# Attention-times-values in split precision: column-packed fp32 matmuls become full-width fp32r triples in a gated cross-attention and FFN kernel

## The chip, the core and the metric

The kernel runs on one core of a Trainium2 chip. The metric is device time in microseconds (us) of one execution, as the median of several. The engines are named as the profile names them: PE is the matrix engine (PEld its weight loads), DVE the vector engine, ACT the scalar engine, POOL the GpSimd engine, SP the engine that issues most transfers.

## The reference

```python
x = x + tanh(g_xattn) * xattn(layernorm(x), ctx, ctx)     # grouped-query cross-attention
x = x + tanh(g_ffn)   * ffn(layernorm(x))                 # silu(x Wg^T) * (x Wu^T), then Wd^T

q = (queries @ Wq); k = (keys @ Wk); v = (values @ Wv)    # 32 query heads, 8 key/value heads, head size 32
attn = softmax(q k^T / sqrt(32))
out  = attn v                                             # the product that the change touches
return out @ Wo
```

There are 16 batch entries of 128 tokens and 128 context rows, width 1024, all in fp32. The FFN has 2752 hidden columns.

## The kernel before

**Two phases.** The first does attention for four batch entries at a time (a group, g = 0 to 3, 512 tokens), the second does the FFN for half of the tokens at a time. The change touches the first phase only.

**Split precision.** A product of fp32 matrices is mostly made from fp32r operands: a matrix is kept as a high part (the value rounded to fp32r by an ACT copy) and a low part (the value minus the high part, by DVE's `minus`). `three` (lines 1591 to 1595) then issues three matmuls: high by high, high by low, low by high. The projections, the scores (L1634, L1635) and the output product (`o_part`) all work so. Two things do not: transposes, and the product of probabilities and values.

**The softmax loop of a group.** A unit n (32 in a group) is one batch entry with four query heads that belong to four key/value heads. On PE the step n is: `scores(n)` into PSUM bank n % 3; two eighths of a query projection (`q_part`, six matmuls, n < 22) or, from n = 22 to 29, one `o_part` (three matmuls); `transpose_p(n - 3)`, four transposes of normalised probabilities into PSUM bank 3 + n % 2; and at even n from 6, `weigh_values(m)` for the pair m = (n - 6) / 2 of units, into bank 5. From n = 22 the transposes stand ahead of the `o_part`. There are 16 pairs in a group, 64 in all. The loop on ACT has per step `exps(n)` (four exponentials with their sums), at odd n from 7 `o_out` (the high part of a pair's output), every fourth step `q_out` (two copies), and some splits of weights (`COL_STEP`, `ROW_STEP`). The loop on DVE has `row_max(n)`, `invert(n - 1)`, `q_out`, splits, `o_out` (the low part) and, last in the step, `pt_out(n - 3)`: the transposed probabilities are copied from PSUM to `pt`. POOL multiplies each unit's exponentials by the inverted sums (L709). Each engine works its list in order and waits on semaphores: `transpose_p(n)` waits for `normed` (POOL) and for the `pt_out` of unit n - 2; `weigh_values(m)` waits for the `pt_out` of units 2m and 2m + 1 and for `o_lo` of pair m - 1, as both write bank 5; `scores(n)` waits for the exponentials of unit n - 3.

**`weigh_values` before.** For each of the four heads j one plain fp32 matmul: the stationary operand is a 128 x 32 slice of `vc` (context rows by head columns), the moving one is 128 x 256 of `pt`, and `tile_position=(0, HD * j)` sets it in the j-th 32 columns of the array, so that the four write different partitions of the same bank.

**Values.** `kv(G, b)` projects keys and values of a batch entry into PSUM bank b % 2. `kv_out` on ACT copies keys to `kn` and values to `vc` (fp32), and `kv(G, b + 2)` waits for that.

Of the kernel before, what the change touches and what calls it, by code (L numbers as in the profile page):

```python
# [97 lines left out]
def gated_cross_attention_ffn(nc, x, ctx_t, wc, wr, wf, wm, wd, g_xattn, g_ffn, x1d, hs, ws, out):  # L98

    with ExitStack() as ctx:  # L100
# [18 lines left out]
        x1 = at("x1", [P, NB, D], F32, o_x1)  # L119
        pt = at("pt", [P, 2, 4, 2 * P], F32, o_x1)  # L120
        kc_h = at("kc_h", [P, 2, TOK], F32R, o_kc)
        kc_l = at("kc_l", [P, 2, TOK], F32R, o_kc + 4096)
        vc = at("vc", [P, NB, 2 * P], F32, o_vc)
        pb = at("pb", [P, 4, HALF], F32, o_pb)
# [13 lines left out]
        ct_l = at("ct_l", [P, 2, K8, P], F32R, o_kb + 8192)  # L138
        ct_raw = at("ct_raw", [P, 2, K8 * P], F32, o_vp)

        end = [o_small]
# [73 lines left out]
        def sem(name):  # L215
            return ctx.enter_context(nc.semaphore(name))
# [19 lines left out]
        q_hi, q_lo = sem("q_hi"), sem("q_lo")  # L236
        pt_ready = sem("pt_ready")
        o_hi, o_lo = sem("o_hi"), sem("o_lo")
        v_ready = sem("v_ready")
        k_hi, k_lo = sem("k_hi"), sem("k_lo")  # L240
# [13 lines left out]
        tg_ready = sem("tg_ready")  # L254
        kb_zero = sem("kb_zero")
        kb_first = sem("kb_first")
        kb_in = [sem(f"kb_in{c}") for c in range(2)]
        maxed = sem("maxed")
        exped = sem("exped")
# [421 lines left out]
        def _(pool):  # L681
# [6 lines left out]
            pool.wait_ge(consts, 1)  # L688

            def rsqrt1(G, t, calls):  # L690

                pool.wait_ge(mv1_ready, G * NB + (t + 1))
                pool.sem_inc(passed, 1)
                nc.gpsimd.tensor_scalar(ve[:, t:t + 1], mv[:, t, 1:2], EPS, None, ALU.add).then_inc(ve_ready, 1)
                pool.wait_ge(ve_ready, calls)
                nc.gpsimd.tensor_tensor(rstd[:, t:t + 1], ve[:, t:t + 1], mhalf[:, :], ALU.pow).then_inc(rs1, 1)

            def body(g, last):

                pool.wait_ge(kv_done, g * NB + NB)  # L700
                pool.sem_inc(passed, 1)
                nc.gpsimd.memset(kb_h[:, :, :].bitcast(F32), 0.0)
                nc.gpsimd.memset(kb_l[:, :, :].bitcast(F32), 0.0).then_inc(kb_zero, 1)
                for n in range(UNITS):

                    pool.wait_ge(inverted, g * UNITS + (n + 1))
                    p = pb[:, n % 4, :].rearrange("p (j k) -> p j k", j=4)
                    r = bass.AP(rinv, (n % 4) * 4, [[16, P], [1, 4], [0, P]])
                    nc.gpsimd.tensor_tensor(p, p, r, ALU.mult).then_inc(normed, 1)  # L709
                if not last:  # L710
                    for t in range(NB):
                        rsqrt1(g + 1, t, g * NB + (NB + t + 1))
# [146 lines left out]
        def _(act):  # L859
# [22 lines left out]
            def kv_out(G, b):  # L882
                act.wait_ge(kv_done, G * NB + (b + 1))
                if b >= 2:
                    act.wait_ge(kt_done, G * NB + (b - 1))
                copy(kn[:, b % 2, :], ps[:, b % 2, 0:2 * P]).then_inc(k_nat, 1)
                copy(vc[:, b, :], ps[:, b % 2, 2 * P:4 * P]).then_inc(v_ready, 1)

# [11 lines left out]
            def q_out(g, i):  # L900
                act.wait_ge(wc_used, g * NQ + (i + 1))
                copy(qo_h[0:H2, i, :], ps[0:H2, q_bank(i), :], SCALE)
                copy(qo_l[H2:P, i, :], ps[H2:P, q_bank(i), :], SCALE).then_inc(q_hi, 1)

            def exps(g, n):
# [15 lines left out]
            def body(g, last):  # L921
# [6 lines left out]
                for n in range(STEPS + 1):  # L928
                    if n >= 7 and n % 2 == 1:
                        o_out(g, (n - 7) // 2)  # L930
                    if n < UNITS:
                        exps(g, n)
# [225 lines left out]
        def _(dve):  # L1158
# [14 lines left out]
            def split_ct(G, b):  # L1173
                dve.wait_ge(ct_hi, G * NB + (b + 1))
                minus(ct_l[:, b % 2, :, :], ct_raw[:, b % 2, :].rearrange("p (k m) -> p k m", k=K8),
                      ct_h[:, b % 2, :, :]).then_inc(ct_lo, 1)

            def k_out(G, b):
                dve.wait_ge(k_hi, G * NB + (b + 1))
# [39 lines left out]
            def pt_out(g, n):  # L1219
                m, gi = n // 2, n % 2  # L1220
                dve.wait_ge(pt_done, g * UNITS + (n + 1))
                if m >= 2:
                    dve.wait_ge(pv_done, g * PAIRS + (m - 1))
                nc.vector.tensor_copy(pt[:, m % 2, :, gi * P:(gi + 1) * P],  # L1224
                     ps[:, 3 + n % 2, :].rearrange("p (j q) -> p j q", j=4)).then_inc(pt_ready, 1)

# [66 lines left out]
            def body(g, last):  # L1293
# [46 lines left out]
                if not last:  # L1340
# [5 lines left out]
                    normalise1(G, 2, next_x(2))  # L1346
                    normalise1(G, 3, next_x(3))
                    split_ct(G, 2)
                    split_wc(G, 0)
                    split_ct(G, 3)  # L1350
                    k_out(G, 0)
                    xt_out(G, 0)
                    xt_out(G, 1)
                    split_wc(G, 1)
                    k_out(G, 1)
                    xt_out(G, 2)
                    xt_out(G, 3)
                    k_out(G, 2)
                    split_wc(G, 2)
# [157 lines left out]
            first_stats(1)  # L1517
            normalise1(0, 0, x1[:, 0, :])
            normalise1(0, 1, x1[:, 1, :])
            split_ct(0, 2)  # L1520
            first_stats(2)
            first_stats(3)
            normalise1(0, 2, x1[:, 2, :])
            dve.wait_ge(tg_ready, 1)
            normalise1(0, 3, x1[:, 3, :])
            split_ct(0, 3)
            k_out(0, 0)
            xt_out(0, 0)
            k_out(0, 1)
            xt_out(0, 1)  # L1530
            split_wc(0, 0)
            xt_out(0, 2)
            xt_out(0, 3)
            split_wc(0, 1)
            k_out(0, 2)
            split_wc(0, 2)
# [53 lines left out]
        def _(pe):  # L1590
# [23 lines left out]
            def scores(g, n):  # L1614
# [10 lines left out]
                if n == 1:  # L1625
                    pe.wait_ge(v_ready, g * NB + NB)
                elif n == 2:
                    pe.wait_ge(k_lo, g * NB + NB)
# [9 lines left out]
            def transpose_p(g, n):  # L1638
                pe.wait_ge(normed, g * UNITS + (n + 1))
                if n >= 2:  # L1640
                    pe.wait_ge(pt_ready, g * UNITS + (n - 1))
                for j in range(4):
# [3 lines left out]
            def weigh_values(g, m):  # L1646
                pe.wait_ge(pt_ready, g * UNITS + (2 * m + 2))
                if m >= 1:
                    pe.wait_ge(o_lo, g * PAIRS + m)
                k, b = m // NB, m % NB  # L1650
                for j in range(4):
                    head = slice(HD * j, HD * j + HD)
                    ins = pe.matmul(ps[head, 5, 0:2 * P], vc[:, b, k // 2 * P + HD * j:k // 2 * P + HD * j + HD],  # L1653
                                    pt[:, m % 2, j, :], start=True, stop=True, tile_position=(0, HD * j))
                ins.then_inc(pv_done, 1)
# [6 lines left out]
            def kv(G, b, ks=range(K8)):  # L1662
                if ks[-1] == K8 - 1:
                    pe.wait_ge(ct_lo, G * NB + (b + 1))
                if b >= 2:
                    pe.wait_ge(v_ready, G * NB + (b - 1))
                for k in ks:
# [25 lines left out]
            def body(g, last):  # L1693
                pe.wait_ge(xt1_lo, g * 8 + 8)
                pe.wait_ge(v_ready, g * NB + NB - 1)
                q_tile(g, 0, range(K8))
# [287 lines left out]
```

## Time and profile before

| | |
|---|---|
| Median of 3 executions | 1922.43 us (1920.96 to 1923.87) |
| The profiled execution | 1922.43 us |
| Its span in the trace | 1920.6 us |
| Busy: PE, PEld | 1895.6 us (99%), 1550.0 us (81%) |
| Busy: DVE, POOL, ACT | 1246.0 us (65%), 854.3 us (44%), 825.6 us (43%) |
| First phase | to about 620 us of the span |

The span is cut by the profile into 40 slices, and PE's busy tenths are 9 in all but the first. A matmul's row in a timeline has a start and a duration, and durations overlap since matmuls are pipelined: what a matmul costs is the distance from its start to the next one's. A group's softmax loop takes about 84 us in the trace.

### The profile page before, as it was taken

How to read it: one execution, taken by the hardware profiler on the slowest of the kernel's cores; microseconds unless marked ns; L12 is line 12 of the kernel's file. 1: busy time of each engine (PE TensorE's matmuls, PEld its weight loads, DVE VectorE, ACT ScalarE, POOL GpSimd, SP SyncE). 2: the span in 40 equal slices, each digit the busy share in tenths (PEclk: the TensorE clock that was granted, in tenths of full speed). 3: DMA queues.
4: the chain of work that ended last, by engine and by line, in shares of the span. 5: the costliest groups of instructions: out<-in, count | busy, mean ns of one | idle time of the engine just before them, and what ended most of it. 6: DMA issues, size and time to landing. Idle time of an engine off the chain costs nothing.

```text
span 1920.6 us, 27413 instructions
## 1 busy us (share of the span) xinstructions
PE 1895.6 (99%) x9312; PEld 1550.0 (81%) x9312; DVE 1246.0 (65%) x1750; ACT 825.6 (43%) x1981; POOL 854.3 (44%) x632
## 2 busy tenths in 40 slices
PE   7999999999999999999999999999999999999999
PEld 6878878877877888888888788888888888887887
DVE  7878787787787865555554567765555555545565
ACT  4763682684485533333332344443333333333333
POOL 1330340241144588888888311115665766630000
PEclk9999999999999999999999999999999999999999
DMA  5335316225325243545445776652332233257665
GB/s 209 86 118 183 98 49 252 97 72 199 127 61 198 110 159 135 182 159 179 148 169 208 269 233 215 237 187 91 110 109 89 102 110 108 88 193 256 219 221 184
DMA packets 125948, 298.78 MB, mean 156 GB/s; under 512 B 12704, under 2 KB 21920, under 8 KB 120480
## 3 DMA queue, kind: packets, MB, share of 16 engines
q1 hardware_dynamic: 125568, 297.06, 45.3%
q8 instruction: 54, 0.88, 0.2%
q10 hardware_dynamic: 288, 0.52, 0.1%
q14 instruction: 38, 0.31, 0.1%
HBM read 221.25 MB, written 71.57 MB: 152 GB/s over the span
## 4 chain that ended last, share of the span: by engine, by line
PE 90%; DVE 4%; ACT 2%; DMA 2%; issue 1%; POOL 0%; SPq 0%; POOLq 0%; DVEq 0%; ACTq 0%
PE ps L1593 28%; PE ps L1595 27%; PE ps L1594 27%; PE ps L1643 2%; PE ps L1653 1%; PE ps L1634 1%; ACT pb L910 1%; PE ps L1635 1%; DMA xo<-x1d 1%; DVE nmx L1212 1%; PE ps L1689 1%; PE ps L1809 1%; DVE pt L1224 1%; PE ps L1798 0%; ACT wr_h L861 0%
## 5 line engine op out<-in xcount | busy, mean ns | idle before, releaser
L1593 PE MATMUL ps<-xop_h,w_h 128*128 128x512 f32 x1208 | 471.8, 391 | 0.0
L1595 PE MATMUL ps<-xop_h,w_l 128*128 128x512 f32 x1208 | 470.1, 389 | 0.0
L1594 PE MATMUL ps<-xop_l,w_h 128*128 128x512 f32 x1208 | 470.0, 389 | 0.0
L1161 DVE TENSOR_TENSOR bl<-raw,bh 128x1024 fp32r<-128x1024 f32 x154 | 198.4, 1296 | 144.6 <-ACT bh L861 144.5
L1595 PEld LDWEIGHTS ps<-xop_h,w_l 128*128 128x128 f32 x1208 | 226.8, 188 | 47.3
L1593 PEld LDWEIGHTS ps<-xop_h,w_h 128*128 128x128 f32 x1208 | 226.8, 188 | 46.6 <-DVE cc L1405 0.3
L1594 PEld LDWEIGHTS ps<-xop_l,w_h 128*128 128x128 f32 x1208 | 226.9, 188 | 46.0
L861 ACT ACTIVATE bh<-raw 128x1024 fp32r<-128x1024 f32 x154 | 163.1, 1061 | 231.9 <-PE ps L1595 215.8
L1161 DVE TENSOR_TENSOR w_l<-fraw,w_h 128x512 fp32r<-128x512 f32 x130 | 135.7, 1044 | 185.8 <-ACT w_h L861 185.8
L1593 PE MATMUL ps<-bh 128*128 128x512 f32 x616 | 244.0, 396 | 6.3 <-DVE xo L1496 3.8
L1595 PE MATMUL ps<-bh,bl 128*128 128x512 f32 x616 | 240.7, 391 | 0.0
L1594 PE MATMUL ps<-bl,bh 128*128 128x512 f32 x616 | 240.5, 390 | 0.0
L709 POOL TENSOR_TENSOR pb<-pb,rinv 128x512 f32<-128x512 f32 x128 | 143.4, 1122 | 208.8 <-DVE rinv L1217 208.8
L861 ACT ACTIVATE w_h<-fs 128x512 fp32r<-128x512 f32 x168 | 105.9, 632 | 286.5 <-PE ps L1595 272.0
L910 ACT ACTIVATE pb<-ps,nmx 128x128 f32<-128x128 f32 x512 | 182.2, 377 | 55.8 <-DVE nmx L1212 55.2
L1161 DVE TENSOR_TENSOR w_l<-fs,w_h 128x512 fp32r<-128x512 f32 x168 | 172.7, 1029 | 7.0 <-ACT w_h L861 7.0
L1593 PEld LDWEIGHTS ps<-bh 128*128 128x128 f32 x616 | 116.0, 188 | 32.0 <-DVE xo L1496 4.7
L1595 PEld LDWEIGHTS ps<-bh,bl 128*128 128x128 f32 x616 | 116.0, 188 | 24.8
L1594 PEld LDWEIGHTS ps<-bl,bh 128*128 128x128 f32 x616 | 116.2, 189 | 23.1
L777 POOL TENSOR_TENSOR hb<-hb,cc 128x512 f32<-128x512 f32 x42 | 54.3, 1292 | 170.3 <-ACT hb L1035 164.4
L910 ACT ACTIVATION_READ_ACCUMULATOR pb<-ps,nmx 128x1 f32 x512 | 110.1, 215 | 0.0
L1593 PE MATMUL ps<-wr_h,qo_h 128*128 128x512 f32 x256 | 104.5, 408 | 0.0
(156 smaller groups left out, 3421.1 us busy)
## 6 DMA issues: line engine op xcount, KB each, us to landing
fraw<-in_wf SPq DMA_DIRECT2D x42, 1024.0 KB, 5.1
raw<-hs SPq DMA_DIRECT2D x154, 256.0 KB, 3.1
hs<-hsum SPq DMA_DIRECT2D x22, 1280.0 KB, 5.7
raw<-ws SPq DMA_DIRECT2D x110, 256.0 KB, 3.8
wc_raw<-in_wc SPq DMA_DIRECT2D x44, 512.0 KB, 4.5
dw<-in_wd SPq DMA_DIRECT2D x11, 1024.0 KB, 7.7
hs<-hb SPq DMA_DIRECT2D x44, 256.0 KB, 2.0
raw<-in_wd SPq DMA_DIRECT2D x44, 256.0 KB, 3.6
```

Of the source, the lines that this page charges most:

```text
L709: nc.gpsimd.tensor_tensor(p, p, r, ALU.mult).then_inc(normed, 1)
L777: nc.gpsimd.tensor_tensor(h[:, 1, :], h[:, 1, :], cc[:, 1, :], ALU.mult).then_inc(h_ready, 1)
L861: return nc.scalar.activation(out, in_, ACT.Copy, scale=scale)
L910: ins = nc.scalar.activation(pb[:, n % 4, j * P:(j + 1) * P], ps[:, n % 3, j * P:(j + 1) * P], ACT.Exp, bias=nmx[:, n % 4, j:j + 1], accum ...
L1161: return nc.vector.tensor_tensor(out, whole, hi.bitcast(F32), ALU.subtract)
L1212: nc.vector.tensor_reduce(nmx[:, n % 4, :], ps[:, n % 3, :].rearrange("p (j k) -> p j k", j=4), AX_X, ALU.max, negate=True).then_inc(maxed, 1)
L1224: nc.vector.tensor_copy(pt[:, m % 2, :, gi * P:(gi + 1) * P], ps[:, 3 + n % 2, :].rearrange("p (j q) -> p j q", j=4)).then_inc(pt_ready, 1)
L1593: pe.matmul(out, w_hi_, m_h, start=first, stop=False, skip_group_check=goes_on)
L1594: pe.matmul(out, w_hi_, m_l, start=False, stop=False, skip_group_check=goes_on)
L1595: return pe.matmul(out, w_lo_, m_h, start=False, stop=last, skip_group_check=goes_on)
L1634: pe.matmul(ps[:, n % 3, cols], q[:, iq, toks], kb_h[:, b, cols], start=True, stop=False)
L1643: ins = pe.transpose(ps[:, 3 + n % 2, j * P:(j + 1) * P], pb[:, n % 4, j * P:(j + 1) * P], ident[:, :])
```

## The change

The product of probabilities and values takes split precision too. `pt` becomes `pt_h` and `pt_l`, `vc` becomes `vc_h` and `vc_l`. The values of a pair are laid out by POOL (`build_vp`) in zeroed 128 x 128 blocks, one for each head j, in which only the columns of head j are filled, so that four full-width products add up in one accumulation and each head's rows of the result get only its own product. `weigh_values` becomes four calls of `three`, 12 matmuls. ACT gets a `pt_out` that makes `pt_h`; DVE's `pt_out` makes `pt_l` from PSUM and `pt_h`; DVE gets a `v_out` for each batch entry.

```diff
-        pt = at("pt", [P, 2, 4, 2 * P], F32, o_x1)
+        pt_h = at("pt_h", [P, 2, 4, 2 * P], F32R, o_x1)
+        pt_l = at("pt_l", [P, 2, 4, 2 * P], F32R, o_x1 + 8192)
-        vc = at("vc", [P, NB, 2 * P], F32, o_vc)
+        vc_h = at("vc_h", [P, NB, 2 * P], F32R, o_vc)
+        vc_l = at("vc_l", [P, NB, 2 * P], F32R, o_vc + 4096)
...
+            def build_vp(m):
+                a, b = m // NB // 2, m % NB
+                for vp, vc in ((vp_h, vc_h), (vp_l, vc_l)):
+                    dst = bass.AP(vp, (m % 2) * 4 * P, [[8 * P, P], [P + HD, 4], [1, HD]])
+                    ins = nc.gpsimd.tensor_copy(dst, vc[:, b, a * P:(a + 1) * P].rearrange("p (j d) -> p j d", j=4).bitcast(F32))
+                ins.then_inc(vp_built, 1)
...
+                nc.gpsimd.memset(vp_h[:, :, :, :].bitcast(F32), 0.0)
+                nc.gpsimd.memset(vp_l[:, :, :, :].bitcast(F32), 0.0).then_inc(vp_zero, 1)
+                pool.wait_ge(vp_zero, g + 1)
+                pool.sem_inc(passed, 1)
+                pool.wait_ge(v_lo, g * NB + NB)
+                pool.sem_inc(passed, 1)
+                build_vp(0)
+                build_vp(1)
                 for n in range(UNITS):
...
                     nc.gpsimd.tensor_tensor(p, p, r, ALU.mult).then_inc(normed, 1)
+                    if n >= 5 and n % 2 == 1:
+                        m = (n - 5) // 2
+                        pool.wait_ge(pv_done, g * PAIRS + (m + 1))
+                        pool.sem_inc(passed, 1)
+                        build_vp(m + 2)
...
+            def pt_out(g, n):                        # on ACT
+                m, gi = n // 2, n % 2
+                act.wait_ge(pt_done, g * UNITS + (n + 1))
+                if m >= 2:
+                    act.wait_ge(pv_done, g * PAIRS + (m - 1))
+                copy(pt_h[:, m % 2, :, gi * P:(gi + 1) * P],
+                     ps[:, 3 + n % 2, :].rearrange("p (j q) -> p j q", j=4)).then_inc(pt_hi, 1)
...
                         o_out(g, (n - 7) // 2)
+                    if 3 <= n < UNITS + 3:
+                        pt_out(g, n - 3)
                     if n < UNITS:
                         exps(g, n)
...
+            def v_out(G, b):                         # on DVE
+                dve.wait_ge(v_hi, G * NB + (b + 1))
+                minus(vc_l[:, b, :], ps[:, b % 2, 2 * P:4 * P], vc_h[:, b, :]).then_inc(v_lo, 1)
...
             def pt_out(g, n):
                 m, gi = n // 2, n % 2
-                dve.wait_ge(pt_done, g * UNITS + (n + 1))
-                if m >= 2:
-                    dve.wait_ge(pv_done, g * PAIRS + (m - 1))
-                nc.vector.tensor_copy(pt[:, m % 2, :, gi * P:(gi + 1) * P],
-                     ps[:, 3 + n % 2, :].rearrange("p (j q) -> p j q", j=4)).then_inc(pt_ready, 1)
+                dve.wait_ge(pt_hi, g * UNITS + (n + 1))
+                where = (slice(None), m % 2, slice(None), slice(gi * P, (gi + 1) * P))
+                minus(pt_l[where], ps[:, 3 + n % 2, :].rearrange("p (j q) -> p j q", j=4), pt_h[where]).then_inc(pt_lo, 1)
...
             def weigh_values(g, m):
-                pe.wait_ge(pt_ready, g * UNITS + (2 * m + 2))
+                pe.wait_ge(pt_lo, g * UNITS + (2 * m + 2))
+                pe.wait_ge(vp_built, g * PAIRS + (m + 1))
                 if m >= 1:
                     pe.wait_ge(o_lo, g * PAIRS + m)
-                k, b = m // NB, m % NB
                 for j in range(4):
-                    head = slice(HD * j, HD * j + HD)
-                    ins = pe.matmul(ps[head, 5, 0:2 * P], vc[:, b, k // 2 * P + HD * j:k // 2 * P + HD * j + HD],
-                                    pt[:, m % 2, j, :], start=True, stop=True, tile_position=(0, HD * j))
+                    ins = three(ps[:, 5, 0:2 * P], vp_h[:, m % 2, j, :], vp_l[:, m % 2, j, :],
+                                pt_h[:, m % 2, j, :], pt_l[:, m % 2, j, :], j == 0, j == 3)
                 ins.then_inc(pv_done, 1)
```

The waits for `v_ready` become waits for `v_lo`. The calls of `v_out` stand in DVE's list between two groups, each ahead of a split of context or a `k_out`.

On PE, an even step of the loop before: the transposes, the pair's product, the next scores.

```order
L1643 MATMUL ps<-ident,pb 128x128 x4
L1653 MATMUL ps<-pt,vc 32x256 x4
L1634 MATMUL ps<-kb_h,qo_h 128x256
L1635 MATMUL ps<-kb_l,qo_h 128x256
L1634 MATMUL ps<-kb_h,qo_l 128x256
L1635 MATMUL ps<-kb_l,qo_l 128x256
```

The same place now, from the transposes (here L1690) to the first scores (L1681).

```order
L1690 MATMUL ps<-ident,pb 128x128 x4
L1640 MATMUL ps<-pt_h,vp_h 128x256
L1641 MATMUL ps<-pt_l,vp_h 128x256
L1642 MATMUL ps<-pt_h,vp_l 128x256
L1640 MATMUL ps<-pt_h,vp_h 128x256
L1641 MATMUL ps<-pt_l,vp_h 128x256
L1642 MATMUL ps<-pt_h,vp_l 128x256
L1640 MATMUL ps<-pt_h,vp_h 128x256
L1641 MATMUL ps<-pt_l,vp_h 128x256
L1642 MATMUL ps<-pt_h,vp_l 128x256
L1640 MATMUL ps<-pt_h,vp_h 128x256
L1641 MATMUL ps<-pt_l,vp_h 128x256
L1642 MATMUL ps<-pt_h,vp_l 128x256
L1681 MATMUL ps<-kb_h,qo_h 128x256
```

Four packed matmuls have become twelve of full width; nothing else has moved on PE.

On ACT, four steps of the loop before (qo 64x512 is `q_out`, qo 128x2x128 is `o_out`, pb are the exponentials).

```order
L910 ACTIVATE pb,sums<-ps,nmx 128x128 x4
L861 ACTIVATE wc_h<-wc_raw 128x1024
L910 ACTIVATE pb,sums<-ps,nmx 128x128 x4
L861 ACTIVATE qo_h<-ps 64x512
L861 ACTIVATE qo_l<-ps 64x512
L861 ACTIVATE qo_h<-ps 128x2x128
L910 ACTIVATE pb,sums<-ps,nmx 128x128 x8
```

And the same four steps now.

```order
L888 ACTIVATE pt_h<-ps 128x4x128
L945 ACTIVATE pb,sums<-ps,nmx 128x128 x4
L888 ACTIVATE wc_h<-wc_raw 128x1024
L888 ACTIVATE pt_h<-ps 128x4x128
L945 ACTIVATE pb,sums<-ps,nmx 128x128 x4
L888 ACTIVATE qo_h<-ps 64x512
L888 ACTIVATE qo_l<-ps 64x512
L888 ACTIVATE qo_h<-ps 128x2x128
L888 ACTIVATE pt_h<-ps 128x4x128
L945 ACTIVATE pb,sums<-ps,nmx 128x128 x4
L888 ACTIVATE pt_h<-ps 128x4x128
L945 ACTIVATE pb,sums<-ps,nmx 128x128 x4
```

Ahead of each unit's exponentials now stands a copy of the probabilities of the unit three before.

## Rows read from the trace of the kernel before

**Rows 1.** The page: the span, and the clock granted to PE in 40 slices.

```profile
span 1920.6 us, 27413 instructions
...
PEclk9999999999999999999999999999999999999999
```

**Rows 2.** Windows, the softmax loops of groups 0 and 1: stretch, length, busy by engine.

```profile
52.03:137.00 84.97, 83.29 (x566) 64.42 (x565) 72.19 (x133) 66.23 (x293) 34.28 (x32) 1.00 0.27 79
209.49:293.45 83.96, 83.12 (x565) 64.28 (x563) 70.30 (x133) 66.25 (x292) 36.39 (x32) 1.00 0.26 79
```

**Rows 3.** Timeline of PE, two steps: start, duration, what, [idle before].

```profile
232.26 0.60 PE L1643 MATMUL ps<-ident,pb 128*128 128x128 f32 x4
232.61 0.36 PE L1634 MATMUL ps<-kb_h,qo_h 128*128 128x256 f32 x1
232.81 0.28 PE L1635 MATMUL ps<-kb_l,qo_h 128*128 128x256 f32 x1
...
233.16 0.40 PE L1593 MATMUL ps<-xt_h,wc_h 128*128 128x512 f32 x1
...
234.56 0.60 PE L1643 MATMUL ps<-ident,pb 128*128 128x128 f32 x4
235.09 0.64 PE L1653 MATMUL ps<-pt,vc 128*32 128x256 f32 x8
235.66 0.39 PE L1634 MATMUL ps<-kb_h,qo_h 128*128 128x256 f32 x1
235.88 0.28 PE L1635 MATMUL ps<-kb_l,qo_h 128*128 128x256 f32 x1
...
236.24 0.39 PE L1593 MATMUL ps<-xt_h,wc_h 128*128 128x512 f32 x1
```

**Rows 4.** Line 1653, the pair's product: count, duration in ns, first and last start.

```profile
L1653 PE MATMUL ps<-pt,vc x512: 376/379/404, 66.9 to 606.4; 128*32 128x256 f32 x171
```

**Rows 5.** Timeline of PE, the pair's product at step 24, groups 0 and 1.

```profile
114.31 0.64 PE L1653 MATMUL ps<-pt,vc 128*32 128x256 f32 x8 [1.24 <-DVE qo_l L1161]
```

```profile
270.92 0.64 PE L1653 MATMUL ps<-pt,vc 128*32 128x256 f32 x8 [0.39 <-DVE qo_l L1161]
```

**Rows 6.** Timeline of ACT, steps 21 to 23 of group 0.

```profile
107.76 1.11 ACT L861 ACTIVATE wr_h<-wr_raw 128x1024 fp32r<-128x1024 f32 x1
...
108.75 0.37 ACT L910 ACTIVATE pb<-ps,nmx 128x128 f32<-128x128 f32 x1
...
110.14 0.59 ACT L861 ACTIVATE qo_h<-ps 64x512 fp32r<-64x512 f32 x1
...
111.36 0.39 ACT L861 ACTIVATE qo_h<-ps 128x256 fp32r<-128x256 f32 x1
```

**Rows 7.** Timeline of DVE, the end of step 23 of group 0.

```profile
112.32 0.68 DVE L1193 SCALAR_TENSOR_TENSOR qo_h<-ps,qo_h 64x512 fp32r<-64x512 f32 x1
113.01 0.69 DVE L1193 SCALAR_TENSOR_TENSOR qo_l<-ps,qo_l 64x512 fp32r<-64x512 f32 x1
113.74 0.42 DVE L1161 TENSOR_TENSOR qo_l<-ps,qo_h 128x256 fp32r<-128x256 f32 x1
```

**Rows 8.** Timeline of ACT between groups 0 and 1: four copies of 128 x 512 from PSUM.

```profile
182.45 2.08 ACT L861 ACTIVATE xt_h<-ps 128x512 fp32r<-128x512 f32 x4
```

**Rows 9.** Groups of instructions, first 560 us: shape, count | busy us, mean ns | idle before.

```profile
L709 POOL TENSOR_TENSOR pb<-pb,rinv 128x512 f32<-128x512 f32 x110 | 122.6, 1116 | 188.6 <-DVE rinv L1217 188.6
...
L1224 DVE COPY pt<-ps 128x512 f32<-128x512 f32 x107 | 72.2, 675 | 5.5 <-PE ps L1643 5.4
...
L1161 DVE TENSOR_TENSOR xt_l<-ps,xt_h 128x512 fp32r<-128x512 f32 x32 | 19.9, 680 | 0.3
...
L702 POOL MEMSET kb_h<- 128x2048 f32 x4 | 7.3, 1815 | 62.5 <-PE ps L1595 62.5
L694 POOL TENSOR_SCALAR ve<-mv 128x1 f32<-128x1 f32 x16 | 7.1, 442 | 149.9 <-DVE mv L1240 149.9
L1161 DVE TENSOR_TENSOR kc_l<-ps,kc_h 128x256 fp32r<-128x256 f32 x16 | 6.8, 423 | 21.6 <-ACT kc_h L861 21.5
```

More of the change, by code:

```diff
@@ L139, in gated_cross_attention_ffn @@
         ct_raw = at("ct_raw", [P, 2, K8 * P], F32, o_vp)
+        vp_h = at("vp_h", [P, 2, 4, P], F32R, o_vp)
+        vp_l = at("vp_l", [P, 2, 4, P], F32R, o_vp + 4096)
         end = [o_small]
@@ L236, in gated_cross_attention_ffn @@
         q_hi, q_lo = sem("q_hi"), sem("q_lo")
-        pt_ready = sem("pt_ready")
+        pt_hi, pt_lo = sem("pt_hi"), sem("pt_lo")
         o_hi, o_lo = sem("o_hi"), sem("o_lo")
-        v_ready = sem("v_ready")
+        v_hi, v_lo = sem("v_hi"), sem("v_lo")
         k_hi, k_lo = sem("k_hi"), sem("k_lo")
@@ L255, in gated_cross_attention_ffn @@
         kb_zero = sem("kb_zero")
+        vp_zero = sem("vp_zero")
         kb_first = sem("kb_first")
         kb_in = [sem(f"kb_in{c}") for c in range(2)]
+        vp_built = sem("vp_built")
         maxed = sem("maxed")
@@ L886, in kv_out @@
                 copy(kn[:, b % 2, :], ps[:, b % 2, 0:2 * P]).then_inc(k_nat, 1)
-                copy(vc[:, b, :], ps[:, b % 2, 2 * P:4 * P]).then_inc(v_ready, 1)
+                copy(vc_h[:, b, :], ps[:, b % 2, 2 * P:4 * P]).then_inc(v_hi, 1)
             def kt_out(G, b):
@@ L1347, in body @@
                     normalise1(G, 3, next_x(3))
+                    v_out(G, 0)
                     split_ct(G, 2)
                     split_wc(G, 0)
+                    v_out(G, 1)
                     split_ct(G, 3)
@@ L1354, in body @@
                     split_wc(G, 1)
+                    v_out(G, 2)
                     k_out(G, 1)
@@ L1357, in body @@
                     xt_out(G, 3)
+                    v_out(G, 3)
                     k_out(G, 2)
@@ L1518, in _ @@
             normalise1(0, 0, x1[:, 0, :])
+            v_out(0, 0)
             normalise1(0, 1, x1[:, 1, :])
@@ L1524, in _ @@
             dve.wait_ge(tg_ready, 1)
+            v_out(0, 1)
             normalise1(0, 3, x1[:, 3, :])
@@ L1528, in _ @@
             xt_out(0, 0)
+            v_out(0, 2)
             k_out(0, 1)
@@ L1534, in _ @@
             split_wc(0, 1)
+            v_out(0, 3)
             k_out(0, 2)
@@ L1625, in scores @@
                 if n == 1:
-                    pe.wait_ge(v_ready, g * NB + NB)
+                    pe.wait_ge(v_lo, g * NB + NB)
                 elif n == 2:
@@ L1640, in transpose_p @@
                 if n >= 2:
-                    pe.wait_ge(pt_ready, g * UNITS + (n - 1))
+                    pe.wait_ge(pt_lo, g * UNITS + (n - 1))
                 for j in range(4):
@@ L1665, in kv @@
                 if b >= 2:
-                    pe.wait_ge(v_ready, G * NB + (b - 1))
+                    pe.wait_ge(v_lo, G * NB + (b - 1))
                 for k in ks:
@@ L1694, in body @@
                 pe.wait_ge(xt1_lo, g * 8 + 8)
-                pe.wait_ge(v_ready, g * NB + NB - 1)
+                pe.wait_ge(v_lo, g * NB + NB - 1)
                 q_tile(g, 0, range(K8))
```

## The prediction, as it was put on record before the changed kernel ran

> **What bounds the kernel now.** I read first the page's head and its clock row, since a PE that is busy 99% of the time sets the end only if its busy time is work and not waiting: the granted clock is 9 tenths or more in every slice, so all durations are those of 2.4 GHz [rows 1]. Then the windows of the first phase, as the change touches nothing else. A softmax loop takes 84.97 us in group 0 and 83.96 in group 1, of which PE is busy all but 1.7 and 0.8; DVE is busy 72 and 70, ACT 66, POOL 34 to 36 [rows 2]. Then PE's timeline in that loop, read by starts: every matmul starts a fixed distance behind the one before, with hardly a gap [rows 3]. So PE's list sets the length of the loop, and whatever is added to that list is paid in full. DVE and ACT have room, 12 and 18 us a loop, but their work hangs in the same ring of waits, so their room has to be looked at step by step.
>
> **PE: the pair's product, before.** Two neighbouring steps differ only by it [rows 3]. Without it, from the transposes at 232.26 to the first projection matmul behind the scores at 233.16: 0.90 us. With it, 234.56 to 236.24: 1.68 us. So a pair's product costs 0.78 us, everything in: 0.57 us from its first matmul to the scores (235.09 to 235.66), some 0.18 ahead of it (the transposes hold 0.53 in place of 0.35) and 0.03 behind. It happens 64 times: 512 rows, eight to a pair [rows 4]. Each of the eight lasts 379 ns, and all eight together 0.64 us, so the four heads plainly run side by side.
>
> **PE: after.** The new 12 matmuls are fp32r, 128 x 128 stationary and 256 columns moving, the shape of the score matmuls. From the second score matmul at 232.81 to the end of that run at 233.16 three of them take 0.35 us, 0.117 each [rows 3]. The first behind the transposes takes 0.20, but that is a cost of following a transpose: today the scores pay it, after the change the product pays it and the scores no longer do. So a pair costs 12 x 0.117 = 1.40 us where it cost 0.78: +0.62, and over 64 pairs +40 us. Bounds: if the entry gap of 0.18 and the 0.03 stay on top, +0.83, which is +53 us; if nobody pays the 0.08 behind the transposes any more, +0.54, which is +35 us. I take +40, as the score rows have the same shape, type and weight load.
>
> At this place two rules pull apart. The trace has 0.57 us for the four fp32 heads [rows 3]. The Trainium skill, FP8 and Floating Point Precision, TensorE Precision Notes, says that true fp32 takes four passes through the array: 4 heads x 4 passes are 16 passes of 256 columns against 12 now, so that by the count of passes alone the change would save a quarter of this product. Its TensorEngine Tiling (Array Packing), Overview and Key Properties, says that 128 x 32 tiles work in parallel, up to four times, and that a change of tiling mode drains the engine; by that rule the packed product costs four passes plus the drain and the change loses the packing. The rows bear out the second, in the eight overlapping records and in the 0.18 us ahead of them; the sum goes by the rows.
>
> **ACT: 128 new copies.** `pt_out` on ACT is a 128 x 512 copy from PSUM; four of them in a row take 2.08 us, so 0.52 each [rows 8], 32 in a loop 17 us. It also waits: in step n it waits for the transposes of step n, which stand at the end of PE's step, before `exps(n)` may start. So exponentials begin about 2.3 us into the step and not 0.7. Does anything ask for them sooner? `scores(n + 3)` does and `transpose_p(n)` in step n + 3, three steps or 7 to 9 us later. `exps` take 1.39 us (108.75 to 110.14), `q_out` 1.2, `o_out` 0.3, a split about 1.0 [rows 6]. In the stretch with `q_part` four steps of ACT hold 4 x (1.39 + 0.52) + 1.2 + 2 x 0.3 + 1.0 = 10.4 us. A step of PE without the product is the 0.90 from above and six projection matmuls in 1.40 (233.16 to 234.56), 2.3 us [rows 3]; four steps are 4 x 2.3 + 2 x 0.78 = 10.8 now and 4 x 2.3 + 2 x 1.40 = 12.0 after the change. ACT fits with 1.6 us in hand. In steps 22 to 29 a step has three such matmuls, 0.90 + 0.70 = 1.6 us, so two of them grow from 4.0 to 4.6 us; ACT's two are 2 x 1.91 + 0.3 = 4.1: it fits, with little. Over the loop ACT goes to 66 + 17 = 83 us [rows 2] of some 95.
>
> Where it shows is step 24. There the pair's product already waits for `o_lo`, 1.24 us in group 0 and 0.39 in group 1 [rows 5], because DVE does `q_out` first (112.32 to 113.74) and then `o_out` [rows 7]. I followed ACT's list from the start of step 21 (time 0) with the durations above: copy of unit 18 from 2.3 (its transposes), exponentials to 4.3, row split to 5.2, copy to 5.8, exponentials to 7.2, `q_out` to 8.4, `o_out` to 8.7. DVE's `q_out` then starts at 8.4 and ends at 9.8, its `o_out` at 10.2, PE can go on at 10.3. PE on its own would be there after 2.3 + 3.0 + 1.6 + 1.6 = 8.5. The wait becomes 1.8 us, 0.6 more in group 0 and 1.4 more in each of the three others (I take group 1's row for them): +4.8 us. In the other steps the same reckoning leaves 0.2 us or more to spare; if each `q_out` step lost 0.5, six a loop, that would be +12, and I keep this for the range.
>
> **DVE.** Its `pt_out` changes from a copy to a subtraction of the same size: 675 ns to 680 [rows 9], nothing. `v_out` is a 128 x 256 subtraction from PSUM like `kc_l`, 423 ns, 16 of them, 7 us of DVE, between the groups, where DVE stands waiting for ACT and PE (`kc_l` alone has 21.6 us of idle ahead of it [rows 9]). I count 0; without cover it would be 7.
>
> **POOL.** New per loop: two memsets of half of `kb_h`'s 1815 ns [rows 9], 1.8 us, at the end of the projections, where two query tiles of PE (11 us) still lie ahead; and 32 small copies. A copy of 128 elements is not in the trace: between 0.44 us (`ve`, one element) and 1.12 us (`pb`, 512 elements, two inputs) [rows 9]; I take 0.5, nearer to the small one. Two a pair, behind a wait for the product that last read the buffer; that buffer is wanted four PE steps later, some 9 us. POOL has 2 x 1.12 + 1.0 = 3.2 us of work in two steps of 4.6 or more. But POOL stands in that wait, and behind it is the multiplication of the next unit, whose exponentials are done at about the same time; that costs it up to 1 us, out of about 3. I count 0. With copies as dear as `pb` POOL's two steps hold 4.5 us of work, and where PE's two take 4.6 (five pairs a loop, 20 in all) up to 0.7 us might be lost each time: +14.
>
> **Sum.** +40 + 4.8 = +45, on the profiled execution's 1922.43 (span 1920.6 and 1.8 around it), which is also the median of the runs: 1967 us. Its own range is 1956 to 1982.
>
> **Rivals.**
> (a) *ACT becomes what sets the loop.* For it: the ring exponentials, transposes, copy, subtraction, product now goes through ACT twice, in order, and ACT's room in steps 22 to 29 is half a microsecond in two steps. Against it: three steps of distance. If 0.3 us were lost at each of the 128 units: +38 on top, 2005 us.
> (b) *POOL is late.* The dear copies and the wait ahead of the next multiplication make `transpose_p` wait: +14 on top, 1981 us; it lies at the edge of the forecast's range.
> (c) *Less than priced:* the lower bound of the pair, +35, and the old waits (1.24 + 3 x 0.39 = 2.4 [rows 5]) swallowed by the slower PE in place of grown: 1955 us, and 1950 with a few tenths won in each tail.
> (d) *The other side: faster.* The 0.57 us would be only the part of the packed product that shows, the rest being paid inside the scores and projections behind it. Each of its records lasts 379 ns against the 280 of a score matmul [rows 3, 4]; if each held the array for two runs of 0.117, the eight would be 1.87 us against 1.40 now, 0.47 saved, 30 us over 64 pairs: 1892 us. It decides if the stream behind a product runs slower than elsewhere; but the scores behind it take 0.58 (235.66 to 236.24) against 0.55 (232.61 to 233.16), so nothing is hidden there [rows 3]. The Trainium skill's four passes (the page on FP8 and Floating Point Precision, named above) would come out this way.
>
> **How the numbers follow.** The forecast has 70%, (a) 13%, (b) 6%, (c) 7%, (d) 3%, and 1% for no change because the loop proves to have hidden room. Leaving out (d) and most of (a), the range is 1953 to 1990. A difference over 0.2% (3.8 us) counts as one: slower 0.96, same 0.01, faster 0.03.
>
> **What would show it.** In the changed profile the product's 12 matmuls should start 0.117 us apart, transposes hold 0.35 us ahead of them and the scores 0.47 behind; a loop should be 94 to 96 us long, with PE still busy but for 2 to 3 us; the product at step 24 should wait 1 to 2 us for `o_lo`; ACT busy in a loop 83 to 87 us, the FFN unchanged. A loop over 100 us with PE waiting for DVE or POOL in most steps would be (a) or (b); starts 0.14 or more apart would make the first term wrong.

## The result, and the profile after

The changed kernel takes 1975.36 us (median of 4, 1974.56 to 1978.11) against 1922.61 before: 53 us slower, a ratio of 1.0277 with a 95% interval of 1.026 to 1.0295. The forecast was 1967, its range 1953 to 1990. The profiled execution took 1973.73 us.

Page of the changed kernel: span, clock and the chain by engine.

```profile
span 1971.4 us, 28273 instructions
...
PEclk9999999999999999999999999999999999999999
...
PE 83%; DVE 6%; ACT 4%; DMA 3%; POOL 2%; issue 1%; SPq 0%; POOLq 0%; ACTq 0%; DVEq 0%
```

The span has grown by 50.8 us and the granted clock is as before [rows 1], so the clock took no part. The four softmax loops, from the first score to the matmul behind the last pair's product, are where it went: the stretch behind the last loop took 1313.8 us before and takes 1312.7 now. By starts of matmuls the loops took 84.80, 83.96, 83.96 and 84.01 us before and take 97.04, 96.84, 97.06 and 96.84 now, 51.0 us more. Windows of the changed kernel, two of its loops (length, then busy PE, PEld, DVE, ACT, POOL), beside [rows 2]:

```profile
53.26:150.30 97.04, 94.67 (x629) 84.94 (x628) 72.03 (x134) 81.58 (x324) 44.38 (x60) 1.00 0.25 75
222.86:319.70 96.84, 94.64 (x629) 84.92 (x628) 71.88 (x134) 81.59 (x324) 44.38 (x60) 1.00 0.24 75
```

PE's busy time grew by 11.5 us a loop, and what it stands idle grew too, to 2.4 and 2.2 us. ACT grew by 15 us. Between two loops nothing grew: from the end of loop 0 to the start of loop 1 is 72.66 us before and 72.56 now.

Timeline of PE in the changed kernel, one step with a pair's product, which answers to [rows 3]:

```profile
80.41 0.60 PE L1690 MATMUL ps<-ident,pb 128*128 128x128 f32 x4
80.76 0.36 PE L1640 MATMUL ps<-pt_h,vp_h 128*128 128x256 f32 x1
80.96 0.28 PE L1641 MATMUL ps<-pt_l,vp_h 128*128 128x256 f32 x1
81.08 0.28 PE L1642 MATMUL ps<-pt_h,vp_l 128*128 128x256 f32 x1
...
82.16 0.28 PE L1642 MATMUL ps<-pt_h,vp_l 128*128 128x256 f32 x1
82.28 0.28 PE L1681 MATMUL ps<-kb_h,qo_h 128*128 128x256 f32 x1
82.40 0.28 PE L1682 MATMUL ps<-kb_l,qo_h 128*128 128x256 f32 x1
...
82.76 0.40 PE L1640 MATMUL ps<-xt_h,wc_h 128*128 128x512 f32 x1
...
84.15 0.60 PE L1690 MATMUL ps<-ident,pb 128*128 128x128 f32 x4
```

From the transposes to the first matmul behind the scores is 2.35 us (80.41 to 82.76) where it was 1.68, and 0.90 without a product: the pair costs 1.45 us in place of 0.78. The twelve start 0.12 us apart, the first 0.20 before the second; the transposes ahead hold 0.35. Six projection matmuls end the step. Timeline of PE before, where they end behind a packed product (they start at 236.24 [rows 3]):

```profile
237.60 0.60 PE L1643 MATMUL ps<-ident,pb 128*128 128x128 f32 x4
```

They took 1.36 us there (236.24 to 237.60) and take 1.39 now (82.76 to 84.15). So a whole step with a product is 3.74 us where it was 3.04, 0.70 more.

The waits of the product, timeline of PE in the changed kernel at steps 8 and 24 of group 0:

```profile
74.73 0.36 PE L1640 MATMUL ps<-pt_h,vp_h 128*128 128x256 f32 x1 [0.48 <-DVE qo_l L1198]
...
122.88 0.36 PE L1640 MATMUL ps<-pt_h,vp_h 128*128 128x256 f32 x1 [1.41 <-DVE qo_l L1198]
```

The one at step 24 was 1.24 in group 0 and 0.39 in a later group [rows 5]; it is 1.41 in all four now. The one at step 8 is new. At step 32 the product waits 0.40 us in each group, where it waited 0.44. What stands ahead of the product at step 24, on ACT and DVE (same kernel):

```profile
119.64 0.61 ACT L888 ACTIVATE qo_h<-ps 64x512 fp32r<-64x512 f32 x1
...
120.87 0.38 ACT L888 ACTIVATE qo_h<-ps 128x256 fp32r<-128x256 f32 x1
120.88 0.69 DVE L1234 SCALAR_TENSOR_TENSOR qo_h<-ps,qo_h 64x512 fp32r<-64x512 f32 x1 [0.21 <-ACT qo_l L888]
...
122.30 0.42 DVE L1198 TENSOR_TENSOR qo_l<-ps,qo_h 128x256 fp32r<-128x256 f32 x1
```

ACT is late with `q_out` (119.64), DVE's `q_out` waits for it, and `o_out` (122.30), which the product needs, stands behind that. Before, DVE itself was late: it began `q_out` at 112.32, a microsecond after ACT had ended its own [rows 6, 7].

### The profile page after: what moved, and what is told of

It reads as the page before. It is cut to its first block, busy times and chain, and to the rows that moved or that the text cites. A ratio compares the mean times of both kernels' runs of the same rounds, so it can differ in the third digit from the quotient of the medians.

```text
span 1971.4 us, 28273 instructions
## 1 busy us (share of the span) xinstructions
PE 1942.0 (99%) x9568; PEld 1632.8 (83%) x9568; DVE 1257.7 (64%) x1766; ACT 887.0 (45%) x2109; POOL 898.5 (46%) x768
## 4 chain that ended last, share of the span: by engine, by line
PE 83%; DVE 6%; ACT 4%; DMA 3%; POOL 2%; issue 1%; SPq 0%; POOLq 0%; ACTq 0%; DVEq 0%
PE ps L1640 26%; PE ps L1642 26%; PE ps L1641 26%; ACT pb L945 2%; PE ps L1690 2%; PE ps L1682 1%; PE ps L1681 1%; DMA xo<-x1d 1%; DMA raw<-ws 1%; DVE qo_l L1234 1%; DVE qo_h L1234 1%; DVE wc_l L1198 1%; DVE kb_h L1248 1%; PE ps L1855 1%; ACT wc_h L888 1%
## 5 line engine op out<-in xcount | busy, mean ns | idle before, releaser
L731 POOL TENSOR_TENSOR pb<-pb,rinv 128x512 f32<-128x512 f32 x128 | 133.2, 1041 | 201.7 <-DVE rinv L1258 201.7
L945 ACT ACTIVATION_READ_ACCUMULATOR pb<-ps,nmx 128x1 f32 x512 | 117.5, 230 | 0.0
L1198 DVE TENSOR_TENSOR pt_l<-ps,pt_h 128x512 fp32r<-128x512 f32 x128 | 87.6, 684 | 29.7 <-ACT pt_h L888 29.1
```

Source lines behind the costliest of these rows:

```text
L945: ins = nc.scalar.activation(pb[:, n % 4, j * P:(j + 1) * P], ps[:, n % 3, j * P:(j + 1) * P], ACT.Exp, bias=nmx[:, n % 4, j:j + 1], accum ...
L1198: return nc.vector.tensor_tensor(out, whole, hi.bitcast(F32), ALU.subtract)
```

## The experiments

The loops' lengths below are the sum over the four groups, from starts in each profile. That number is 336.7 us in the kernel before and 387.8 in the changed one.

**product_only.** Only the twelve matmuls.

```diff
-                minus(pt_l[where], ps[:, 3 + n % 2, :]...).then_inc(pt_lo, 1)
+                nc.vector.tensor_copy(pt_h[where], ps[:, 3 + n % 2, :]...).then_inc(pt_lo, 1)   # waits as before the change
-                        build_vp(m + 2)
+                        pool.sem_inc(vp_built, 1)
-                    if 3 <= n < UNITS + 3:
-                        pt_out(g, n - 3)          # ACT
-            v_out(...)                            # all of them; ACT's copy of values signals v_lo
...                                               # pt_h and vc_h are read in place of pt_l and vc_l
```

> The kernel before with the changed kernel's 12 full-width matmuls a pair and nothing of the rest: DVE copies the transposed probabilities once as before, into an fp32r tile, ACT and DVE make no low parts, POOL builds the blocks once a group and not for each pair (so that the low parts and later pairs' values are left out of the product). Theory (the twelve cost 0.66 us a pair more in PE's list, 42 us, and the slower PE swallows the old waits for o_lo, 4 us): 1960 to 1965. Rival (most of the 53 us is made by the copies and builds, and the matmuls hide in waits): 1950 or less.

Measured: 1965.23 us (1964.54 to 1965.98), ratio 1.0221 (1.0204 to 1.0238), 43 us slower, the theory's number; loops 379.2. Windows of two loops, and the pair's product at steps 8 and 24 of group 0:

```profile
52.79:147.59 94.80, 94.31 (x629) 84.90 (x628) 70.72 (x134) 67.60 (x292) 37.35 (x32) 1.00 0.25 77
220.16:314.96 94.80, 94.31 (x629) 84.89 (x628) 70.70 (x134) 67.60 (x292) 37.35 (x32) 1.00 0.25 77
...
73.63 0.36 PE L1629 MATMUL ps<-pt_h,vp_h 128*128 128x256 f32 x1
...
120.19 0.36 PE L1629 MATMUL ps<-pt_h,vp_h 128*128 128x256 f32 x1
```

PE is busy all but 0.5 us, and the only wait of the product left is 0.40 us at step 32: the wait at step 24 is gone. So PE's own list is worth 43 us of the 53. The other 10 (8.6 in the loops of the two profiles) are lateness that the copies bring, and it arises at two steps only. Counted from the start of the loop, the product of step 8 comes at 20.84 us here (73.63 less 52.79) and at 21.47 in the changed kernel (74.73 less 53.26), 0.63 later; that of step 24 comes 2.22 later, and the loop ends 2.23 later. In between and behind, the difference stays within 0.03 us. Over the four groups step 8 costs 2.2 us and step 24 costs 6.3.

**support_only.** The kernel before with ACT's copy in its new place, DVE waiting for it.

```diff
+                    if 3 <= n < UNITS + 3:
+                        pt_out(g, n - 3)          # ACT, into a tile that nobody reads
                     if n < UNITS:
                         exps(g, n)
...
-                dve.wait_ge(pt_done, g * UNITS + (n + 1))
-                if m >= 2:
-                    dve.wait_ge(pv_done, g * PAIRS + (m - 1))
+                dve.wait_ge(pt_hi, g * UNITS + (n + 1))
                 nc.vector.tensor_copy(pt[...], ps[...]).then_inc(pt_ready, 1)
```

> The kernel before (packed fp32 product) with ACT's copy of every transposed unit ahead of its exponentials, and DVE's copy waiting for it; the ACT copy's output is read by nobody. Theory (PE sets the loop and the new work only lengthens the waits at two or three steps of a group): 1922 + 3 to 8 us. Rival (the added trip through ACT costs at every unit): +20 us or more.

Measured: 1947.46 us (1946.36 to 1950.53), ratio 1.013 (1.0111 to 1.0149), against 1921.52 for the kernel before measured beside it: 26 us, the rival's number. Loops 361.5, 24.8 more. Windows of the loop of group 1 and of a stretch near its end, and PE's timeline around that:

```profile
216.63:307.60 90.97, 85.26 (x565) 65.54 (x563) 71.28 (x133) 81.29 (x324) 34.22 (x32) 0.98 0.23 72
298.40:301.80 3.40, 3.40 (x13) 2.71 (x12) 2.56 (x5) 3.38 (x7) 1.04 (x1) 0.52 0.00 0
...
295.98 0.66 PE L1653 MATMUL ps<-ident,pb 128*128 128x128 f32 x4 [0.92 <-POOL pb L711]
297.36 0.64 PE L1663 MATMUL ps<-pt,vc 128*32 128x256 f32 x8 [0.72 <-DVE qo_l L1173]
...
299.31 0.63 PE L1604 MATMUL ps<-wr_l,qo_h 128*128 128x512 f32 x1
299.73 0.63 PE L1605 MATMUL ps<-wr_h,qo_l 128*128 128x512 f32 x1
```

PE is idle 4.7 to 5.7 us a loop. The loss does not lie at every unit, as the rival had it, but at a few: in group 1 the product waits for `o_lo` at steps 8, 12, 16, 20, 24, 30 and 32 (3.9 us in seven waits), the transposes at steps 24 and 32 wait for `pt` and for POOL. So the copies are not nearly hidden behind PE's old list.

A part of the 24.8 us is not waiting but a slower PE. Behind the waits of 0.92 and 0.72 us at step 32 the granted clock is 0.52 of full speed for a stretch, and matmuls of 512 columns start 0.42 us apart (299.31 to 299.73) in place of 0.23. Three of the four loops have one such stretch; PE is busy 85.3 to 85.4 us in these and 84.1 in the fourth, which has the same waits. By starts each stretch costs about 1.3 us, 4 us in all. The loops of the kernel before, of product_only and of the changed kernel have none.

The trip alone costs 26 us and the matmuls alone 43; together they cost 53 and not 69. So behind the longer list of PE 16 of the 26 are not paid: most of the waits are gone, and with them the low clock.

**high_only.** From the other side: all copies and builds, but a short product.

```diff
-                    ins = three(ps[:, 5, 0:2 * P], vp_h[...], vp_l[...], pt_h[...], pt_l[...], j == 0, j == 3)
+                    ins = pe.matmul(ps[:, 5, 0:2 * P], vp_h[...], pt_h[...], start=j == 0, stop=j == 3)
```

> The pair's product keeps only the high-by-high matmul of each head, 4 in place of 12; the low parts are left out of this product, all copies, subtractions and POOL builds stay. Theory (PE's list sets the loop, each full-width matmul of 256 columns costs 0.12 us): 8 fewer a pair, 0.96 us, 61 us over 64 pairs, so 1975 - 61 = 1914 us, plus what the waits grow when PE is faster: 1915 to 1925. Rival (ACT's added copies have become what sets the loop, about 83 us busy of 97): the loop hardly gets shorter than 90 us, so 1945 us or more.

Measured: 1946.66 us (1944.36 to 1947.98), ratio 1.0126 (1.0109 to 1.0143). The rival's number again, though not quite its reason: the loops (358.2, about 89.5 each) are not set by ACT's busy time (81.2 us in each of the first three). The waits for `o_lo` and `pt` are back as in support_only (in group 1 1.26 us at step 8, 0.56 at 12, 16 and 20, 1.42 at 24), and two of the four loops have a stretch at the low clock. Eight matmuls fewer a pair are 61 us of PE's list and bought 29.

**wide_fp32.** Full width without packing, in plain fp32.

```diff
-                    ins = three(ps[:, 5, 0:2 * P], vp_h[...], vp_l[...], pt_h[...], pt_l[...], j == 0, j == 3)
+                    ins = pe.matmul(ps[:, 5, 0:2 * P], vp_h[...].bitcast(F32), pt_h[...].bitcast(F32), start=j == 0, stop=j == 3)
```

> The pair's product is four plain fp32 matmuls on the full-width blocks, read from the high parts alone (low parts left out of this product). Theory (an fp32 matmul holds the array for four passes, and only the packing of four heads made it cheap before): 16 passes of 0.117 are 1.9 us a pair against 1.44 now, +28 us: 2003. Rival (plain fp32 costs what the packed records showed, 0.14 us a head, packing or not): 4 x 0.14 = 0.57 us, 0.87 less than now, 1920.

Measured: 1990.14 us (1989.17 to 1994.66), ratio 1.0348 (1.0331 to 1.0365), 15 us over the changed kernel where 28 were expected; loops 403.3. Timeline of PE:

```profile
252.99 0.60 PE L1690 MATMUL ps<-ident,pb 128*128 128x128 f32 x4
253.43 1.89 PE L1699 MATMUL ps<-pt_h,vp_h 128*128 128x256 f32 x8
254.97 0.47 PE L1681 MATMUL ps<-kb_h,qo_h 128*128 128x256 f32 x1
255.28 0.28 PE L1682 MATMUL ps<-kb_l,qo_h 128*128 128x256 f32 x1
```

Four fp32 matmuls, two records each, take 1.54 us (253.43 to 254.97), 0.385 us a matmul, 3.2 times an fp32r one of the same shape (0.12). The same four heads packed by columns took 0.57 [rows 3]. So packing was worth 2.7 times. The Trainium skill's four passes for true fp32 (FP8 and Floating Point Precision, TensorE Precision Notes) fit the order of the 0.385, which is somewhat less than four times 0.12. What the Trainium skill says of different tiles, that they can execute in parallel (TensorEngine Tiling (Array Packing), Key Properties), is what the 0.57 shows.

**o_first.** The changed kernel, DVE's list only.

```diff
+                    if n >= 7 and n % 2 == 1:
+                        o_out(g, (n - 7) // 2)
                     if n % 4 == 3 and n < UNITS - 8:
                         q_out(g, n // 4 + 2)
...                                               # o_out was here, behind q_out and the splits
```

> The changed kernel with DVE's o_out ahead of q_out and of the splits in each odd step. Theory (the waits at steps 8, 24 and 32 are o_lo standing behind q_out on DVE, 0.5 + 1.4 + 0.4 us a group): most of them go, 6 to 9 us less, 1967. Rival (those waits only hide the exponentials' own lateness, which comes up next): within 2 us of 1975.

Measured: 1968.88 us (1966.77 to 1970.26), ratio to the kernel before 1.0238 (1.022 to 1.0255), 6.5 us less than the changed kernel, as the theory had it. Loops 383.0. The wait at step 8 is gone, that at step 24 is 0.40; the one at step 32 is 0.50. That is the fastest form with the whole split product that was run, and it is still 46 us behind the kernel before.

**high_only_o_first.** The same on high_only.

> high_only (4 matmuls a pair, low parts left out of the product) with DVE's o_out ahead of q_out and the splits. high_only was at 1947 us, 25 over the kernel before, though its PE list is no longer than that one's. Theory (the 25 us are mostly the product waiting for o_lo behind q_out on DVE): the waits of 1.3, 0.6, 0.6, 0.6 and 1.4 us a loop go, 1925 to 1932. Rival (the 25 us are the exponentials begun late, because ACT's copy waits for the transposes ahead of them): 1940 or more.

Measured: 1951.32 us (1948.45 to 1953.89), ratio 1.0144 (1.0123 to 1.0166). No gain at all, and the loops are 6.5 us longer (364.7): the rival's number, but not by its reason. The wait has moved. Timeline of PE at step 8 of group 1, where the product alone had waited 1.26:

```profile
236.79 0.71 PE L1699 MATMUL ps<-pt_h,vp_h 128*128 128x256 f32 x4 [0.25 <-DVE qo_l L1198]
...
238.12 0.38 PE L1681 MATMUL ps<-kb_h,qo_h 128*128 128x256 f32 x1 [0.62 <-DVE qo_l L1234]
```

With `o_out` first `q_out` is late, and the scores, which need the next query tile, wait for it. So the same order of DVE gained 6.5 us behind PE's long list and nothing behind the short one.

**before_o_first.** The same on the kernel before.

> The kernel before with DVE's o_out ahead of q_out and the splits. Theory: its waits for o_lo (1.24 us in group 0, 0.39 in three groups at step 24, 0.44 in each at step 32) go: 2 to 4 us less, 1918 to 1920. Rival: the wait moves to q_lo or to the exponentials, no difference.

Measured: 1925.56 us (1922.73 to 1926.79, 10 runs), ratio 1.0009 (0.9999 to 1.0019): no gain, the rival. Loops 337.1 against 336.7: group 0 won 0.5 us and each of the others lost 0.25 to 0.3.

**support_only_late and after_both.** ACT's copy behind the exponentials; after_both also has the order of o_first on DVE.

```diff
-                    if 3 <= n < UNITS + 3:
-                        pt_out(g, n - 3)
                     if n < UNITS:
                         exps(g, n)
+                    if 3 <= n < UNITS + 3:
+                        pt_out(g, n - 3)
```

> support_only with ACT's copy of the transposed unit behind the step's exponentials in place of ahead of them. support_only was at 1947. Theory (the exponentials stand behind a copy that waits for the end of PE's step, and everything that follows them is late): 1925 to 1932. Rival (it is the copies' 0.5 us of ACT time each that counts, wherever they stand, or o_lo behind q_out on DVE): 1940 or more.

> The changed kernel with both: DVE's o_out ahead of q_out, and ACT's copy behind the exponentials. Theory (PE's own list has 42 us more than before, the other 11 of the 53 us are waits for things that come late): 1963 to 1966. Rival (some of the 11 is not waiting but longer matmul distances): 1969 as with o_out alone.

Measured: 2047.37 us (2045.81 to 2049.17), ratio 1.0647 (1.0628 to 1.0666), and 2050.63 us (2046.54 to 2054.66), ratio 1.0667 (1.0638 to 1.0695). Both theories had the sign wrong: the late copy costs 100 us on top of support_only's 26, and 82 on top of o_first. The two rivals, which expected no gain, did not expect this either. Timeline of support_only_late, steps 27 and 28 of group 1:

```profile
327.52 0.37 ACT L920 ACTIVATE pb<-ps,nmx 128x128 f32<-128x128 f32 x1
327.86 0.61 ACT L863 ACTIVATE pt_h<-ps 128x512 fp32r<-128x512 f32 x1
...
328.50 0.69 DVE L1234 COPY pt<-ps 128x512 f32<-128x512 f32 x1 [1.98 <-ACT pt_h L863]
329.11 0.68 DVE L1224 TENSOR_REDUCE nmx<-ps 128x4 f32<-128x512 f32 x1
...
329.82 0.37 ACT L920 ACTIVATE pb<-ps,nmx 128x128 f32<-128x128 f32 x1 [1.08 <-DVE nmx L1224]
...
331.21 0.61 ACT L863 ACTIVATE pt_h<-ps 128x512 fp32r<-128x512 f32 x1
...
331.85 0.69 DVE L1234 COPY pt<-ps 128x512 f32<-128x512 f32 x1 [1.67 <-ACT pt_h L863]
```

This is a closed ring of 3.35 us a unit (328.50 to 331.85): exponentials, ACT's copy, DVE's copy, `row_max` of the next unit, its exponentials. `row_max` needs nothing of the copy; it only stands behind it in DVE's list. The clock is not what makes it: the loops are about as long in after_both (115.5 to 116.6 us, granted clock 0.97 to 0.99) as here (114.9 to 115.0, granted clock 0.91 to 0.94).

**support_only_lag and after_lag.** DVE's `pt_out` one step later, behind `row_max` and `invert`, on top of the late copy.

```diff
                         invert(g, n - 1)
+                    if 4 <= n < UNITS + 4:
+                        pt_out(g, n - 4)
...
-                    if 3 <= n < UNITS + 3:
-                        pt_out(g, n - 3)
```

> support_only_late (2047 us) with DVE's pt_out one step later, behind row_max and invert of the step. Theory (the 100 us came from DVE's list: row_max of the next unit stood behind a pt_out that waits for ACT's copy, which waits for this unit's exponentials, so that exponentials, copy, pt_out and row_max of every unit ran one after the other): the ring is open, 1922 + 5 to 20 us. Rival (ACT's late copy itself holds PE's transposes): over 2000 still.

> The changed kernel with ACT's copy behind the exponentials and DVE's pt_out one step later behind row_max and invert. Theory (with the ring open only PE's list and o_lo behind q_out are left): 1965 to 1972. Rival (as after_both, 2050).

Measured: 1944.52 us (1943.03 to 1946.73), ratio 1.0111 (1.0094 to 1.0128), and 1975.0 us (1974.59 to 1979.36), ratio 1.0279 (1.0262 to 1.0296). The ring was what cost the 100 us: it is open and they are gone. But 22 of support_only's 26 us stay (2 more than the theory's upper end), and the changed kernel gains nothing (1965 to 1972 was expected). The waits have moved again: in after_lag the one of the product at step 8 is gone and the one at step 24 is 0.55, but near the end of the loop the transposes now wait 1.10 us for `pt_l`. So moving ACT's copy back, with DVE's a step later, only exchanges waits, and the loops stay at 388.1 against 387.8. As two things were moved at once, no run shows what the place of ACT's copy is worth by itself.

**no_rebuild.** POOL's part.

```diff
-                        pool.wait_ge(pv_done, g * PAIRS + (m + 1))
-                        build_vp(m + 2)
+                        pool.sem_inc(vp_built, 1)
```

> The changed kernel with POOL building only the first two pairs' blocks of a group; the later pairs use those values, so their own are left out, and POOL's wait for the product goes too. Theory (POOL's two copies, 0.83 us a pair, and its wait are hidden): within 1 us of 1975. Rival (POOL's part makes the multiplication of the next unit late): 4 us or more less.

Measured: 1974.68 us (1973.84 to 1978.91), ratio 1.0278 (1.0261 to 1.0295): nothing; loops 387.6. POOL's rebuilds and their wait are hidden.

## Why the prediction was right or wrong, point by point

**PE's list sets the loop: right.** product_only leaves PE idle 0.5 us of 94.8.

**The pair, +0.62 us: too low, and this is most of what the sum missed.** From the transposes to the projections behind the scores it is 1.45 against 0.78, +0.67, and over the whole step 3.74 against 3.04, +0.70, as the six projection matmuls behind a packed product took 1.36 us and now take 1.39. The distance is 0.12, not 0.117, and the entry of 0.08 went from the scores to the product as the working said; its comparison ended at the first projection matmul. Over 64 pairs +0.70 is 45 us, where +40 stood. product_only has +42.5 in its loops because the old waits are gone from it: PE stands idle 4.2 us in the four loops of the kernel before and 1.6 in those of product_only. The two rules of the Trainium skill came out as the rows had them: three fp32r matmuls of a head take 0.36 us, one fp32 matmul of full width 0.385, hardly more, while packing is worth 2.7 times.

**ACT's copies, +4.8 us: the place right, one of two steps left out.** The +4.8 is four waits of 1.8 us at step 24, 7.2, less the 2.4 of old waits. Set beside product_only, which no longer has the old waits, the copies cost 8.6 us: 6.3 at step 24 (1.6 a loop in place of 1.8) and 2.2 at step 8. The reckoning at step 24 was good: ACT late with `q_out`, DVE's `q_out` waiting for it, `o_out` behind. The wait at step 8 (0.48 us in group 0, 0.3 to 0.5 in the others, 0.45 to 0.65 over product_only by starts) was passed over with "0.2 us or more to spare". That room was reckoned from the steady part of the loop. At step 8 ACT has no room yet: it begins its first exponentials 1.9 us into the loop (55.18), has splits and `q_out` in its first steps, and is busy 6.96 of the 7 us from 66 to 73. A copy takes ACT 0.48 us from start to start (0.52 was taken), so a loop has 15.4 us more of ACT and not 17. DVE's subtraction takes 684 ns against 680. Groups of instructions of the changed kernel, first 560 us:

```profile
L1198 DVE TENSOR_TENSOR pt_l<-ps,pt_h 128x512 fp32r<-128x512 f32 x96 | 65.7, 684 | 21.4 <-ACT pt_h L888 21.0
L888 ACT ACTIVATE pt_h<-ps 128x512 fp32r<-128x512 f32 x96 | 59.6, 621 | 19.7 <-PE ps L1690 19.6
L701 POOL CAST vp_h<-vc_h 128x128 fp32r<-128x128 f32 x50 | 24.1, 482 | 8.8 <-PE ps L1642 7.8 <-POOL vp_l L719 1.1
L701 POOL CAST vp_l<-vc_l 128x128 fp32r<-128x128 f32 x50 | 17.7, 354 | 0.0
L1198 DVE TENSOR_TENSOR vc_l<-ps,vc_h 128x256 fp32r<-128x256 f32 x16 | 6.8, 423 | 22.1 <-ACT vc_h L888 22.0
```

**DVE's `v_out`: right.** 423 ns and 16 of them, and hidden as counted: they stand between the loops, and from the end of one loop to the start of the next is 72.56 us in the changed kernel and in product_only, which has none of them, and 72.66 in the kernel before.

**POOL: right.** 482 and 354 ns a copy, 0.84 a pair where 1.0 was taken, and no_rebuild shows them hidden.

**The rivals.** (a), ACT as what sets the loop, is false for this kernel: the copies cost 8.6 us in the loops, at two steps. Behind a short list of PE they cost 26, still at a few steps and not 0.3 us at each. (b) fell with no_rebuild. (c) fell with the pair, which cost more and not less; its other half, that the slower PE swallows the old waits, is what product_only shows. (d) fell with product_only: the twelve matmuls lose 43 us where they should have won 30.

**Sum.** The loops measured +51.0 us: 45 for the matmuls, 8.6 for the new lateness, less 2.6 for the old waits. The forecast was 40, 7.2 and 2.4, +45. So the range held, but two terms were too small, the pair by 5 us and step 8 by 2.2, and a third, step 24, was 0.9 too large. Of the signs named ahead, the loop came out at 96.8 to 97.1 us and not 94 to 96, and ACT at 81.6 and not 83 to 87; the others held.

## What to carry to other kernels

A change that loads the setting engine and adds a trip through others has two prices that do not add: here 43 and 26 us alone, 53 together. The trip must be priced against the new, longer list, and step by step from the start of the loop, not from its steady part alone. The price of an exchanged group of matmuls is read from the whole step, with the matmuls behind it. Added work run alone on the old kernel shows how much of it only the new list hides: 26 us of lateness, of which the changed kernel shows 10. Before moving an operation behind another one in one engine's list, follow what stands behind its consumer on the next engine: the 100 us ring went through a `row_max` that had nothing to do with the copy. And a product with 32-column operands, packed four abreast, can beat three fp32r products of full width even in plain fp32: here 0.78 us a pair against about 1.45.

## What the runs showed of the hardware that was not expected

A plain fp32 matmul of full width, 256 columns, took 0.385 us a piece in a run of four, 3.2 times an fp32r one (0.12) and not 4.

In three loops of support_only the granted clock fell to 0.5, that is from 2.4 to 1.2 GHz, behind two waits of PE of 0.92 and 0.72 us, or 0.74 and 1.42, and each time that cost about 1.3 us. In the fourth loop it stayed at 1.00 behind the same waits. What decides between the two no run shows.

The first loop began at 52.03 us in the profile before and at 53.26 after, and between 51.9 and 53.6 us in the profiles of the experiments, before_o_first with 53.27 among them, whose start is word for word that of the kernel before. In the profiles compared PE's first matmuls stand 0.43 us apart, twice the usual 0.23; the first to stand at the usual distance starts at 13.0 us in the profile before and at 15.6 in that after. The doubled distance is that of the stretch at clock 0.52 in support_only, but here the profile has a granted clock of 1.00. Where the usual distance comes late, the first loop begins late: at 12.9 us and a loop at 51.92 in wide_fp32, at 16.1 us and a loop at 53.58 in after_lag. So the scatter of about 1 us comes in the main from there and not from an edit; why the distance changes when it does no run shows.
